# Second expert products in fp32, shares spread in pairs, and the chain of batch 1 first

### What does this kernel compute?

```python
logits = jnp.einsum('bsd,de->bse', input, Wg)
probs = jax.nn.softmax(logits, axis=-1)
top_vals, top_idx = jax.lax.top_k(probs, TOP_K)
top_vals = top_vals / jnp.sum(top_vals, axis=-1, keepdims=True)
onehot = jax.nn.one_hot(top_idx, E, dtype=input.dtype)
scores = jnp.sum(onehot * top_vals[..., None], axis=2)
h = jax.nn.relu(jnp.einsum('ebsd,edh->ebsh', xm, W1) + b1[:, None, None, :])
y = jnp.einsum('ebsh,ehd->ebsd', h, W2) + b2[:, None, None, :]
out = jnp.sum(y * jnp.moveaxis(scores, -1, 0)[..., None], axis=0)
...
x = _layernorm(x + _L0_attn_ref(x, ...))
x = _layernorm(x + _L0_ffn_ref(x, ...))
```

### Which lines change?

The second product takes fp32 weights and the weighed fp32 rows directly: one fp32 product a unit instead of three fp32r products. The stages that split rows and W2 go, and with them their buffers. A share broadcast waits until the one two before it has landed. In the plan, the stages of batch 1's chain get slots of their own and the experts of batch 0 others; batch 1's hidden products are planned from slot `s + 27`. All four tiles of batch 1's first scaling go from VectorE to ScalarE, which needs a shift from VectorE.

```diff
             def experts_out(U):
                 b, u = divmod(U, HU)
-                pe.wait_ge(hs_h_done, U + 1)
-                pe.wait_ge(*lowered(U))
-                for k, (w, h) in enumerate(((w2h, hs_h), (w2l, hs_h), (w2h, hs_l))):
-                    mm = nc.tensor.matmul(y_bank(b)[1], w[:, C * u:C * u + C], h[:, U % HB, :], start=False,
-                                          stop=(k == 2 and u == HU - 1))
-                mm.then_inc(w2_done, 1)
+                pe.wait_ge(w2_loaded, 16)
+                pe.wait_ge(hs_done, U + 1)
+                nc.tensor.matmul(y_bank(b)[1], w2[:, C * u:C * u + C], hs[:, U % SB, :], start=False,
+                                 stop=(u == HU - 1)).then_inc(w2_done, 1)
...
-            def high_hidden(U):
...
-            def low_hidden(U):
...
 def spread(b):
                 for e in range(E):
+                    if e >= 2:
+                        sp.wait_ge(spread_in[e - 2], 16 * (b + 1))
...
 on ScalarE:
+            def first_scaled(b, half):
+                if b:
+                    act.wait_ge(shift1_done, 1)
+                    act.wait_ge(oT_done, b + 1)
+                    for i in range(2 * half, 2 * half + 2):
+                        ins = A(y1[:, i, :], z1[b][:, i, :], ACT.Identity, bias=shift1[:, i:i + 1], scale=rstd[:, 0, i:i + 1])
+                    ins.then_inc(y1_act_done, 1)
...
 plan, before:
-    first_hidden = [*BEFORE_END, *range(s + 1, s + 1 + 2 * (HU - len(BEFORE_END)), 2)]
-        expert(u, first_hidden[u], s, s + 4 + 2 * u)
-            (s + 3, ("token_major", 0)), (s + 3, ("token_major", 1)), (s + 4, ("normalise", 0)), (s + 4, ("normalise", 1)),
-            (s + 12, ("first_scaled", 0)), (s + 12, ("first_scaled", 1)), (s + 15, ("rows_T",)),
-            (s + 20, ("place_shares",)), (s + 24, ("weights_T",)), (s + 23, ("copy_weights",)), (s + 25, ("spread",))))
-        expert(HU + u, e + 2 * u, s + 25, e + LAG + 2 * u)
...
 plan, after:
+            (s + 14, ("first_shift",)), (s + 15, ("first_scaled", 0)), (s + 15, ("first_scaled", 1)), (s + 18, ("rows_T",)),
+            (s + 25, ("place_shares",)), (s + 28, ("weights_T",)), (s + 28, ("copy_weights",)), (s + 28, ("spread",))))
+    first_hidden = [*BEFORE_END, *range(s + 5, s + 5 + 2 * (HU - len(BEFORE_END)), 2)]
+    for u in range(HU):
+        weigh = max(s - 2 + u, first_hidden[u] + 2)
+        expert(u, first_hidden[u], weigh, max(s, weigh + 1) if u > 2 else s, s + 4 + 2 * u)
+    for u in range(HU):
+        weigh = max(s + 37 + u, s + 29 + 2 * u)
+        expert(HU + u, s + 27 + 2 * u, weigh, weigh + 1, s + 41 + 2 * u)
```

More of the change, by code:

```diff
@@ L47, in head_of @@
     return 8 * (g // 2) + 2 * j + g % 2
-def low_on_vector(U):
-    return U % 3 == 1 if U < HU else U % 2 == 1
 def scaled_on_pool(b, half):
@@ L77 @@
 SLOT_ATTEND = UNITS * HEAD_SLOTS
-SB, HB = 8, 6
+SB = 8
 BEFORE_END = (89, 92, 94, 95, 95)
-LAG = 13
 ROWS_BEFORE = 2
@@ L83 @@
 PLACED_ON_SCALAR = (0, 1)
-W_PIECES = 8
+W_PIECES = 4
 ZERO_STEPS = (2, 1, GH, GH)
@@ L133, in plan @@
     for i in range(W_PIECES):
-        put(24 + 5 * i, "split_high", i)
-        put(26 + 5 * i, "split_low", i)
+        put(24 + 8 * i, "split_high", i)
+        put(26 + 8 * i, "split_low", i)
     put(30, "residual_in", 0)
@@ L149, in plan, with expert @@
             (89, ("place_shares",)), (91, ("weights_T",)), (91, ("copy_weights",)), (89, ("spread",))))
[L151 to L161, removed]
+    def expert(U, hidden, weigh, high, out):
+        put(hidden, "hidden", U)
+        put(hidden, "relu", U)
+        put(weigh, "weigh", U)
         put(out, "experts_out", U)
     s = SLOT_ATTEND
-    first_hidden = [*BEFORE_END, *range(s + 1, s + 1 + 2 * (HU - len(BEFORE_END)), 2)]
-    for u in range(HU):
-        expert(u, first_hidden[u], s, s + 4 + 2 * u)
     put_values(s, B * NG - 1, (0, 1))
@@ L171, in plan @@
         put(s + 1, "values", 1, NG - 1, piece)
+    put(s + 2, "residual", 0)
+    put(s + 4, "biases_out", 0)
     mix(1, ((s + 1, ("copy_pv", 1)),
             (s + 3, ("token_major", 0)), (s + 3, ("token_major", 1)), (s + 4, ("normalise", 0)), (s + 4, ("normalise", 1)),
-            (s + 6, ("channels_T",)), (s + 5, ("copy_oT",)), (s + 7, ("project_out",)), (s + 7, ("first_norm",)),
-            (s + 7, ("first_stats", 0)), (s + 9, ("first_stats", 1)), (s + 9, ("first_deviation",)),
-            (s + 12, ("first_scaled", 0)), (s + 12, ("first_scaled", 1)), (s + 15, ("rows_T",)),
-            (s + 16, ("copy_rows",)), (s + 15, ("split_rows",)), (s + 17, ("logits",)), (s + 17, ("copy_logits",)),
-            (s + 19, ("logits_T",)), (s + 19, ("less_max",)), (s + 19, ("exp_logits",)), (s + 19, ("find_top",)),
-            (s + 20, ("place_shares",)), (s + 24, ("weights_T",)), (s + 23, ("copy_weights",)), (s + 25, ("spread",))))
+            (s + 7, ("channels_T",)), (s + 7, ("copy_oT",)), (s + 9, ("project_out",)), (s + 9, ("first_norm",)),
+            (s + 10, ("first_stats", 0)), (s + 11, ("first_stats", 1)), (s + 12, ("first_deviation",)),
+            (s + 14, ("first_shift",)), (s + 15, ("first_scaled", 0)), (s + 15, ("first_scaled", 1)), (s + 18, ("rows_T",)),
+            (s + 18, ("copy_rows",)), (s + 18, ("split_rows",)), (s + 21, ("logits",)), (s + 21, ("copy_logits",)),
+            (s + 23, ("logits_T",)), (s + 23, ("less_max",)), (s + 23, ("exp_logits",)), (s + 23, ("find_top",)),
+            (s + 25, ("place_shares",)), (s + 28, ("weights_T",)), (s + 28, ("copy_weights",)), (s + 28, ("spread",))))
[6 more added lines that the diff above has]
+        expert(HU + u, s + 27 + 2 * u, weigh, weigh + 1, s + 41 + 2 * u)
+    put(s + 39, "residual", 1)
+    put(s + 40, "biases_out", 1)
     def finish(b, slots):
@@ L185, in finish @@
             put(slot, name, b, *(x for x in args if x is not None))
[L187 to L190, removed]
-        expert(HU + u, e + 2 * u, s + 25, e + LAG + 2 * u)
-    f = e + 2 * HU + LAG - 2
+    y = s + 35
+    finish(0, (y, y, y + 2, y + 2, y + 4, y + 5, y + 5, y + 8, y + 8, y + 9, y + 9))
+    f = s + 72
     finish(1, (f, f, f, f + 3, f + 1, f + 3, f + 5, f + 7, f + 2, f + 5, f + 8))
@@ L225, in moe_attention_kernel @@
         w1l = sb("w1l", [P, E * HID], F32R)
-        w2h = sb("w2h", [P, HU * C], F32R)
-        w2l = sb("w2l", [P, HU * C], F32R)
+        w2 = sb("w2", [P, HU * C])
         xT = sb("xT", [P, B, T])
@@ L249, in moe_attention_kernel @@
         shift = sb("shift", [P, NT // 2])
+        shift1 = sb("shift1", [P, NT])
         y1h = sb("y1h", [P, B, T], F32R)
@@ L269, in moe_attention_kernel @@
         raw = sbc.rearrange("p e t -> p (e t)")
-        w1, w2 = raw[:, 0:E * HID], raw[:, E * HID:E * HID + HU * C]
+        w1 = raw[:, 0:E * HID]
         oT, ysb = xT[:, 0, :], xT[:, 1, :]
@@ L281, in moe_attention_kernel @@
         own_high, own_low = y1h, y1l
-        hs_h, hs_l = k_head[:, 0:HB, :], k_head[:, HB:2 * HB, :]
         KEYS, QUERIES = (0, 1), 2
@@ L361, in moe_attention_kernel @@
         y1_pool_done = sem("y1_pool_done")
+        y1_act_done = sem("y1_act_done")
+        shift1_done = sem("shift1_done")
         y1T_done = sem("y1T_done")
@@ L377, in moe_attention_kernel @@
         hs_done = sem("hs_done")
-        hs_h_done = sem("hs_h_done")
-        hs_l_done = sem("hs_l_done")
-        hs_l_vector_done = sem("hs_l_vector_done")
         w2_done = sem("w2_done")
@@ L447, in stacked @@
             return stack_done, n + 1 - sum(stacked_on_pool(m) for m in range(n))
-        def lowered(U):
-            mine = sum(low_on_vector(m) == low_on_vector(U) for m in range(U + 1))
-            return (hs_l_vector_done if low_on_vector(U) else hs_l_done), mine
         def rows_of(j):
@@ L481, in load_w2 @@
             def load_w2():
-                sp.dma_start(w2, w2_in).then_inc(w2_loaded, 16)
+                sp.dma_start(w2[:, :], w2_in).then_inc(w2_loaded, 16)
             def load_w1():
@@ L644, in split_low @@
                 pool.wait_ge(w_high_done, i + 1)
-                w, h, l = ((w2, w2h, w2l), (w1, w1h, w1l))[i // 4]
-                at = slice(T * (i % 4), T * (i % 4 + 1))
-                G.tensor_tensor(l[:, at], w[:, at], h[:, at].bitcast(F32), ALU.subtract).then_inc(w_low_done, 1)
+                at = slice(T * i, T * (i + 1))
+                G.tensor_tensor(w1l[:, at], w1[:, at], w1h[:, at].bitcast(F32), ALU.subtract).then_inc(w_low_done, 1)
             def deviation(n, ready, done):
@@ L684, in _ @@
             stages = {"split_own": split_own, "residual_in": residual_in, "first_scaled": first_scaled, "split_low": split_low,
-                      "first_deviation": first_deviation, "second_deviation": second_deviation, "low_hidden": low_hidden}
+                      "first_deviation": first_deviation, "second_deviation": second_deviation}
             for slot in range(SLOT_FIRST, SLOT_END):
@@ L838, in rows_T @@
             def rows_T(b):
-                pe.wait_ge(y1_pool_done, 1)
-                pe.wait_ge(y1_done, 2 * b + 1)
```

(25 more changed lines are left out.)

### What does the profiler show before the change?

The page is one execution under the profiler, slowest core; times in us unless marked ns, Lnnn a source line. Parts: engine busy times, 40 slices in busy tenths (PEclk is TensorE's granted clock), DMA queues, the critical chain, the costliest instruction groups (busy, mean ns, idle before and its releaser), DMA issues.

```text
span 192.9 us, 3305 instructions; the slowest of 8 cores (184.9 to 192.9 us)
## 1 busy us (share of the span) xinstructions
PE 164.0 (85%) x1023; PEld 111.6 (58%) x1023; DVE 134.5 (70%) x441; ACT 120.6 (63%) x235; POOL 88.4 (46%) x127
## 2 busy tenths in 40 slices
PE   6689888989899998997988988879499939999860
PEld 5477765564655557566444564558366814788630
DVE  7289888687877867859771503989859149789952
ACT  8697696476776768446366692657555529279611
POOL 7676084136556836313343330816513516259612
PEclk9999999999999999999799999999879995599996
DMA  2826837998130300000000018400000293001001
GB/s 51 190 63 176 250 97 231 228 319 232 57 87 0 82 3 0 0 0 3 0 2 2 3 29 229 181 3 0 0 0 0 10 291 142 0 0 54 2 0 54
DMA packets 8689, 14.81 MB, mean 77 GB/s; under 512 B 1680, under 2 KB 2960, under 8 KB 8416
## 3 DMA queue, kind: packets, MB, share of 16 engines
q1 hardware_dynamic: 8672, 14.61, 27.3%
HBM read 10.51 MB, written 3.70 MB: 74 GB/s over the span
## 4 chain that ended last, share of the span: by engine, by line
PE 51%; DVE 14%; issue 10%; DMA 10%; ACT 8%; POOL 4%; SPq 1%; POOLq 1%; ACTq 0%; DVEq 0%
PE ps L793 9%; PE ps L778 9%; PE ps L748 7%; PE ps L878 6%; DMA sbc<-shares 6%; PE ps L896 5%; DVE hs L1280 4%; DVE ps L1165 3%; DMA wqk<-wqk_in 2%; ACT q_full L1017 2%; PE ps L760 2%; PE ps L723 2%; POOL probs L615 2%; DMA shares<-scT 2%; PE ps L762 1%
## 5 line engine op out<-in xcount | busy, mean ns | idle before, releaser
L1165 DVE CUSTOM_DVE_ANT_0 ps<-ps,neg 128x512 f32<-128x512 f32 (+3 forms) x128 | 60.2, 514 | 18.6 <-PE ps L748 18.2
L1027 ACT ACTIVATE probs<-ps 128x512 f32<-128x512 f32 (+1 forms) x96 | 47.8, 530 | 22.9 <-PE ps L778 22.3
L615 POOL TENSOR_SCALAR_AFFINE_SELECT probs<-probs 128x128 f32<-128x128 f32 x64 | 24.6, 406 | 48.9 <-ACT probs L1027 48.9
L676 POOL TENSOR_TENSOR k_head<-hs,k_head 128x512 fp32r<-128x512 f32 x19 | 29.8, 1578 | 30.4 <-ACT k_head L1078 30.4
L778 PE MATMUL ps<-q_full,k_head 128*128 128x512 f32 (+3 forms) x128 | 40.2, 362 | 3.2 <-ACT q_full L1017 3.2
L1280 DVE TENSOR_TENSOR hs<-hs,sbc 128x512 f32<-128x512 f32 x32 | 29.1, 942 | 17.2 <-DMA sbc<-shares 15.5
L748 PE MATMUL ps<-k_head,q_base 128*128 128x512 f32 (+3 forms) x128 | 37.5, 336 | 1.3 <-ACT k_head L1108 1.3
L778 PEld LDWEIGHTS ps<-q_full,k_head 128*128 128x128 f32 x128 | 22.9, 190 | 19.1 <-ACT probs L1027 10.3
L1068 ACT ACTIVATE hs<-ps,packed 128x512 f32<-128x512 f32 x32 | 21.9, 687 | 12.2 <-PE ps L878 12.1
L896 PE MATMUL ps<-k_head,w2h 128*128 128x512 f32 x64 | 26.9, 430 | 2.0 <-DVE k_head L1273 1.0
L793 PE MATMUL ps<-probs,v_aug 128*32 128x256 f32 (+2 forms) x384 | 26.9, 360 | 0.9 <-POOL probs L615 0.7
(11 more groups left out here) (129 smaller groups left out, 207.9 us busy)
## 6 DMA issues: line engine op xcount, KB each, us to landing
sbc<-shares SPq DMA_DIRECT2D x16, 256.0 KB, 6.4
stacks<-y1h SPq DMA_DIRECT2D x8, 256.0 KB, 3.4
sbc<-w_in SPq DMA_DIRECT2D x2, 1024.0 KB, 10.1
k_head<-stacks SPq DMA_DIRECT2D x24, 48.0 KB
q_base<-stacks SPq DMA_DIRECT2D x24, 48.0 KB
stacks<-y1l SPq DMA_DIRECT2D x4, 256.0 KB, 3.9
wqk<-wqk_in SPq DMA_DIRECT2D x4, 128.0 KB, 4.5
xT<-xT_in SPq DMA_DIRECT2D x2, 256.0 KB, 4.2
```

The lines of the kernel that those rows point to most:

```text
L615: G.affine_select(out=v, in_=v, compare_op=ALU.is_ge, fill=0.0, base=0, pattern=pattern, channel_multiplier=-1).then_inc(causal, 1)
L676: G.tensor_tensor(hs_l[:, U % HB, :], hs[:, U % SB, :], hs_h[:, U % HB, :].bitcast(F32), ALU.subtract).then_inc(hs_l_done, 1)
L1027: A(probs[:, gg % 2, j, at:at + width], score_bank(n)[:, 0:width], ACT.Exp).then_inc(exp_done, 1)
L1165: ins = V.tensor_tensor_reduce(scores, scores, neg[:, T - P * (i + 1):T], 1.0, MASKED, ALU.add, ALU.max, smax[:, GH * g + j, i:i + 1])
```

### How long did it take before?

| what | value |
|---|---|
| time, median of 3 runs | 193.65 us (193.38 to 194.61) |
| the profiled execution | 194.62 us |
| its span on the slowest core (core 4) | 192.9 us |
| spans of the eight cores | 184.9 to 192.9 us |
| busy share of the span: TensorE, VectorE, ScalarE, GpSimd | 85%, 70%, 63%, 46% |
| second expert products, matmuls busy (64 + 32 instructions) | 26.9 + 13.4 us |
| splitting of hidden rows: ScalarE, GpSimd + VectorE | 19.8, 29.8 + 10.9 us |
| last second expert product begins | 185.4 us |

### What happened to the run time?

Change in run time: -3.0%.

The changed kernel took 188.56 us (median of 4 runs, 187.86 to 192.65) and the kernel before 194.13 us (median of 4 runs, 193.38 to 194.79): a ratio of 0.970, interval 0.965 to 0.976. It is faster by 3.0%.

A forecast was written before the change was run, and what follows sets the result against it. The prediction took batch 1's chain and TensorE's expert products to bound the kernel by turns behind attention. It summed 193.65 - 12 + 7 = 188.7 and predicted 188.5 us, between 183 and 195.

The forecast's parts named there:

- two things by turns: Behind attention: batch 1's chain from normalise to spread shares, and TensorE with the expert products, bound the kernel by turns.
- the sum of 12 us from the chain: Batch 1's chain and the end: all savings together, 4.0, 1.5, 1.5, 3 and 2 us, were to take off 12 us.
- 4.0 us because normalise no longer stands behind weighings and low parts: VectorE ahead of normalise: weighing and low parts, 2.36 + 1.69 us, put behind it, about 4.0 us less.
- 1.5 us for the scalings of the first norm: First norm: four scalings, 3.04 us on VectorE, expected to take half on ScalarE, about 1.5 us less.
- 1.5 us because no products stand between the transposes and the logits: Between transposes and logits: products of batch 0 no longer stand there, about 1.5 us less, an estimate.
- 3 us because the shares are broadcast in pairs: Spread of shares until the first weighing, 6.01 us: a first pair should land in about half, 3 us less.
- 2 us because a rounding and a low part leave the end: At the end: a last row's low part, 1.60 us, and the rounding ahead of it leave, 2 us less.
- 7.4 us of TensorE for the fp32 products: Second products on TensorE: 0.93 us each instead of 0.70, so 32 add 7.4 us, most counted as paid.
- 12 minus 7: Whole forecast: 12 us saved on the chain and at the end, 7 us added on TensorE, from 193.65 to 188.7 us.
- The half clock: Follow-up theory, not in the prediction: behind idle TensorE it costs about 6.7 of 66.3 us on slowest cores; no chance given.

### Why was the prediction right in its number and wrong in its sum?

The forecast was 188.5 us, and the kernel took 188.56. The number came from errors that cancel, so that it came out this close is luck.

The main cause of the gain is that the fp32 product does away with splitting the weighed rows into a rounded high part and a low part. In the kernel before this took 20 us of ScalarE, 30 of GpSimd and 11 of VectorE, and stood in their queues ahead of work that TensorE waited for (busy us, mean ns | idle time before, and whom the engine waited for):

```profile
L1078 ACT ACTIVATE k_head<-hs 128x512 fp32r<-128x512 f32 x32 | 19.8, 626 | 12.4 <-DVE hs L1280 12.3
L676 POOL TENSOR_TENSOR k_head<-hs,k_head 128x512 fp32r<-128x512 f32 x19 | 29.8, 1578 | 30.4 <-ACT k_head L1078 30.4
L1273 DVE TENSOR_TENSOR k_head<-hs,k_head 128x512 fp32r<-128x512 f32 x13 | 10.9, 835 | 0.1
```

The fp32 products put alone into the kernel before made it 182.95 us (0.944). The same kernel with the splits still run, but read by nobody, took 191.35 us (0.987). So the splits' work itself is worth some 8 us, more than the whole 5.6 us that the change measured, since the change lost 3.5 to 4.0 us elsewhere, by rounding W1 too early (last step below); that the product no longer waits for its parts gives the rest, some 2 us after the price of the slower product (by the interval of that run, 0.975 to 1.000, between nothing and 4.9 us). TensorE, idle for 8 to 10 us between attention and the last product before, is idle for 0.0 us with the fp32 products alone, and in the changed kernel for 0.4 to 1.0 us on seven cores.

Below, "the chain" is batch 1's way from normalise to the broadcast of its shares, and "the stretch" the time from the end of attention to the start of the last second expert product. Step by step:

- The forecast had the kernel bound by two things by turns, the chain and TensorE. This is right for the kernel before. It fails for the changed one, where TensorE is busy for 54.6 of the stretch's 55.0 us. From there a shorter chain brings nothing, and the sum of 12 us from the chain was the wrong way to count.
- It took off 4.0 us because normalise no longer stands behind weighings and low parts. This happens, in about that size: from the end of attention to normalise 5.7 to 8.0 us passed before, and 2.6 to 5.9 after. But with the fp32 products alone, in the old order, it was 1.4 to 3.2 us, so the new order isn't needed for it. And TensorE runs through that time on other products, so this isn't on the path of the changed kernel.
- It took off 1.5 us for the scalings of the first norm, now on ScalarE. They fell from 3.04 to 1.65 us. But it wasn't VectorE that was slow. With the fp32 products alone they stayed on VectorE and took 1.1 us, since GpSimd no longer ran low parts beside them. From normalise to the transposes of the rows 12.1 us passed on the kernel before's core 4, and 12.4 us on the changed kernel's core 0: nothing was won.
- It took off 1.5 us because no products stand between the transposes and the logits any more. They are still there, because TensorE is full. From the transposes to the write of the shares 11.3 us passed on core 4 and 10.3 on core 5 before, and 10.7 on core 0 after.
- It took off 3 us because the shares are broadcast in pairs. The first share arrives earlier on the cores where it was late (6.1 us from the issue to the first weighing on core 4 before, 3.1 to 4.0 on all cores after). With W1 at its old slots the kernel took 184.58 us with pairs and 184.09 with all eight at once again: nothing on the path of a kernel in which TensorE is full.
- It took off 2 us because a rounding and a low part leave the end. This is the right object, and by far too small. I counted the last row's low part and its rounding alone, as waits on the path, and not that 32 roundings and 32 low parts stood in the queues of three engines. This is the step that failed on the side of the gain.
- It added 7.4 us of TensorE for the fp32 products. The mechanism is right, the size too large. A product takes 0.86 us in place of 0.70 (I had 0.93), so 32 x 0.16 = 5.1 us; busy time in the stretch grew by 3.0 us only (from 51.6 us on core 5 before, at full clock, to 54.6), and why by less than 5.1 was not followed. The Trainium skill, page "FP8 and Floating Point Precision", section "TensorE Precision Notes", says that true fp32 takes four passes through the array; the trace agrees nearly, with 0.86 against 0.23 us for one rounded part, a factor of 3.7.
- What the sum lacked: ScalarE comes to the rounding of W1 3.2 to 6.2 us before W1 has landed, by core. With that put back at its old slots the kernel takes 184.58 us instead of 188.56; the slot costs 3.5 to 4.0 us. It stood in the diff (the plan's slots 24 to 50 for W1, where W2 had been), and the sum has no term for it.

So the stretch behind attention gained 11 us (66.3 on core 4 before, 55.0 on core 0 after), where I had 12 minus 7, and attention gave back some 4 to 5 us, where I had nothing.

How the splits held TensorE up is shown by rows in three ways; no run tells their shares apart. First, the queue: with the splits still run, a rounding on ScalarE waited 5.66 us for a weighing that waited for shares, a relu stood behind it, and TensorE waited 2.50 us for that relu, on a product that didn't need the shares. Second, VectorE beside GpSimd: a weighing took 942 ns in the mean in the kernel before, where GpSimd made low parts, and 686 ns with the fp32 products alone. On core 4 before, the 16 weighings that overlapped work of GpSimd took 1203 ns in the mean, and the other 16 took 681, none over 693. The shortest, median and longest of one line, in ns, first before (core 4), then with the fp32 products alone (core 0):

```profile
L1280 DVE TENSOR_TENSOR hs<-hs,sbc x32: 658/684/1781, 118.7 to 181.6; 128x512 f32<-128x512 f32 x32
```

```profile
L1272 DVE TENSOR_TENSOR hs<-hs,sbc x32: 659/686/695, 118.3 to 169.1; 128x512 f32<-128x512 f32 x32
```

The Trainium skill, page "SBUF — State Buffer", section "SBUF: two separate sides", says that VectorE and GpSimd take turns on one pair of ports, which an instruction holds until its end, and that a VectorE operation with two SBUF inputs is concerned when the GpSimd operation reads SBUF. By that rule a weighing that meets a low part waits for it, and the trace agrees: single weighings of before spread from 658 to 1781 ns.

Third, the chain: from the end of attention to the issue of the first share broadcast of batch 1 29.6 to 35.4 us passed in the kernel before, and 25.9 us with the fp32 products alone (27.3 to 29.5 in the changed kernel, so the new order made it no shorter). In the kernel before a late first share went with a longer stretch: on cores 1, 4 and 7 the first weighing started 5.2 to 6.3 us after that issue, and the stretch took 64.1 to 66.4 us; on cores 0, 2, 5 and 6 it was 3.2 to 3.6 us, and 59.3 to 60.8. (Core 3, with 3.3 us and a stretch of 64.9, had lost its time earlier in the chain: it issued the broadcast last.) With the fp32 products alone a first share that came 5.4 to 5.6 us after its issue cost nothing, and the stretch was 53.8 us on every core. No run makes the first share prompt with the splits and the old order in place, so what the lateness alone cost before is not shown.

The half clock was a rival for the gain on the slowest cores. With TensorE's idle time of before filled by matmuls that nobody reads, the clock was full over the stretch on seven cores, and the kernel took 191.91 us, 0.7% less than without: the smaller part.

The rest of the change shows no gain once the products are fp32: with the new order and W1 at its old slots, with or without pairs, the kernel took 184.6 and 184.1 us against 182.95 in the old order. The stretch is 1.1 us longer or more in the new order on every core. With rounded products put back, the new order and the pairs together gave 2.4% (interval 1.5 to 3.3).

### What carries over to other kernels?

When a product in split parts is replaced by one slow product, count first what the splitting does in the queues of the other engines, and whether the slow product then fits into idle time: 5.1 us more of TensorE were cheaper than 60 us of work on three other engines that held it up. Once an engine is busy for all of a stretch, reordering that takes waits off a side chain has nothing left to win: here it brought none. When a list of work at fixed slots gets shorter, look at what moves forward in it, and whether its data are there by then.

### What did the runs show of the hardware that I had not expected?

One load that was awaited too early cost more than its wait. On core 0 of the changed kernel ScalarE waited 6.1 us for W1 and TensorE 5.0 us for ScalarE, and behind that came half clock: over 40 to 60 us the mean granted clock was 0.83, against 1.00 on core 4 before, which is 6.8 of the 20 us at 1.2 instead of 2.4 GHz.

The four scalings of 128x128 fp32 took 3.04 us in the kernel before and 1.1 us with the fp32 products alone, the same instructions on VectorE both times. The mean before, 819 ns, is of two kinds: the first two ran beside two low parts on GpSimd and took 1.30 us each, the last two ran after these and took 0.34 us each. Before on core 4 (VectorE's scalings, GpSimd's low parts), then the scalings of the kernel with the fp32 products alone:

```profile
L1216 DVE TENSOR_SCALAR o_tok<-x_tok,mv,rstd x4: 335/818/1303, 135.1 to 137.8; 128x128 f32<-128x128 f32 x4
...
135.04 2.50 POOL L676 TENSOR_TENSOR k_head<-hs,k_head 128x512 fp32r<-128x512 f32 x2
```

```profile
L1208 DVE TENSOR_SCALAR o_tok<-x_tok,mv,rstd x4: 341/341/346, 132.7 to 133.5; 128x128 f32<-128x128 f32 x4
```

The slowdown of before looked like VectorE's own cost.
